# Attention scores computed in 64-row halves of the PE array, and the routing jobs moved out of their own PSUM bank

## The chip, the cores and the metric

One core of a Trainium2 chip runs the whole program. The metric is the device time of one execution in microseconds. The kernel before took 785.54, 786.74 and 788.2 us in three runs, a median of 786.74 us.

## The reference

`x` is (4, 1024, 256), the context (4, 64, 256). One block of gated cross attention is followed by a gated mixture of experts with 2 of 8 experts for each token:

```python
def _L0_xattn_ref(q, k, v, w_qs, w_ks, w_vs, w_proj, b_proj):
    qh = jnp.einsum('bld,hdk->hblk', q, w_qs)          # 16 heads of 64
    kh = jnp.einsum('bld,hdk->hblk', k, w_ks)
    vh = jnp.einsum('bld,hdk->hblk', v, w_vs)
    attn = jax.nn.softmax(jnp.einsum('hblk,hbmk->hblm', qh, kh), axis=-1)
    out = jnp.einsum('hblm,hbmk->hblk', attn, vh) * qh
    out = out.transpose(1, 2, 0, 3).reshape(q.shape[0], q.shape[1], -1)
    return out @ w_proj.T + b_proj

def _L0_ffn_ref(x, gate_w, w1, w2):                    # xt: x as 4096 rows
    logits = jnp.einsum('td,ed->te', xt, gate_w)
    w_topk, sel = jax.lax.top_k(logits, K)             # K = 2, then softmax
    combine = combine.at[jnp.arange(T)[:, None], sel].add(w_topk)
    h = jax.nn.silu(jnp.einsum('td,edf->tef', xt, w1))
    y = jnp.einsum('tef,efd->ted', h, w2)
    out = jnp.einsum('ted,te->td', y, combine)

x = x + jnp.tanh(g_xattn[0]) * _L0_xattn_ref(_layernorm(x), ctx_1024, ctx_1024, ...)
x = x + jnp.tanh(g_ffn[0]) * _L0_ffn_ref(_layernorm(x), ...)
```

## The kernel before

The program has two stages. The first, `attention`, takes the first 350 us or so; the second, `experts`, takes the rest and goes over 71 blocks of 128 token records. The change touches the first stage and a few small instructions of the second.

The 4096 tokens are cut into 8 groups of 512 (`g`, four tiles `t` of 128 tokens), and the 16 heads into 8 pairs (`p`). One step of the first stage is one pair of one group, `n = 8g + p`. Every engine runs the same list of steps, written out by hand, as a software pipeline. In step `n` TensorE (PE) issues, in this order:

- `project_q(n)`: q of the pair into the bank `q_ps`, 6 matmuls with 512 columns.
- `scores(n-1)`: for each token tile one float32 matmul. The stationary operand is q (128 rows, that is 2 heads of 64, by 128 tokens). The moving operand is `kb`, in which the keys of the two heads stand block-diagonally, with zeros elsewhere, in 128 columns. The result goes to `s_ps`, one bank.
- `transpose_probs(n-4)`: four 128x128 transposes of the probabilities into `pt_ps`.
- `probs_v(n-5)`: probabilities times v, four float32 matmuls that use a 64x64 quarter of the array each, into `ot_ps`.
- `project_out(n-6)`: the output projection, 12 matmuls with 256 columns, into `pair_ps`.
- `small_job`: at some steps one of the side jobs, all in the bank `job_ps`. They are, for the group two back, the transposes of its second LayerNorm (steps 1 and 2, `x2_transpose`), its router logits (step 2, `logits`) and its row positions (step 4, `positions`); and for the next group the transposes of its normalized input (steps 5 and 6, `x_transpose`).

VectorE (DVE) does, in each step, the maximum of the scores, the subtraction, the sum of the exponentials and its reciprocal, the product of the output with q, and the low half of a piece of the expert weights, and at given steps the LayerNorm statistics, the choice of the two experts (`choose`, steps 3 and 4) and the placing of the records (`place`, step 5). ScalarE (ACT) copies q and the transposed probabilities out of PSUM, takes the exponential, and rounds. GpSimd (POOL) normalizes the probabilities, takes the low half of the product, raises the variance to the power -1/2 (`ln_rstd`) and issues the indirect DMAs that scatter the records. Each semaphore wait names a step; there is no scheduler.

PSUM is full: `q_ps`, `s_ps`, `pt_ps` and `job_ps` take one bank each, `ot_ps` and `pair_ps` two.

Of the kernel before, what the change touches and what calls it, by code (L numbers as in the profile page):

```python
# [30 lines left out]
P = 128  # L31
# [6 lines left out]
TG = 4  # L38
# [21 lines left out]
ROUTE = 17  # L60
# [94 lines left out]
def routing_buffers(sb):  # L155

    r = Named()
    r.lg, r.lg2, r.cand, r.pos = (sb(n, [P, TG, E], F32) for n in ("lg", "lg2", "cand", "pos"))
# [34 lines left out]
def choose(nc, dve, job_ps, r, s, carry, g, c):  # L193
# [8 lines left out]
    if c == 0:  # L202
        dve.wait_ge(s.lg_mm, g + 1)
        nc.vector.tensor_copy(r.lg[:, :, :], job_ps[:, 0:TG * E].rearrange("p (t e) -> p t e", t=TG)).then_inc(s.lg_read, 1)
        dve.wait_ge(s.lg_read, g + 1)
    src = r.lg2 if c else r.lg
    link(nc.vector.tensor_reduce(r.top[:, c, :], src[:, :, :], AX.X, ALU.max), 1)
    link(nc.vector.tensor_tensor(r.cand[:, :, :], src[:, :, :], over_e(r.top[:, c, :]), ALU.is_lt), 2)
# [3 lines left out]
    if c == 0:  # L212

        link(nc.vector.scalar_tensor_tensor(r.lg2[:, :, :], r.mask[:, 0], -BIG, r.lg[:, :, :], ALU.mult, ALU.add), 6)
# [5 lines left out]
def place(nc, dve, job_ps, r, s, carry, g, slot, rec):  # L220

    done = g * ROUTE
    dve.wait_ge(s.pos_mm, g + 1)
    nc.vector.tensor_tensor(r.pos[:, :, :], job_ps[:, 0:TG * E].rearrange("p (t e) -> p t e", t=TG), carry.e_off[:, :, :],
                            ALU.add).then_inc(s.pos_read, 1)

    dve.wait_ge(s.ed_done, g + 1)
    nc.vector.tensor_scalar(r.wsum[:, :], r.edelta[:, :], 1.0, None, ALU.add).then_inc(s.route_ops, 1)
    nc.vector.tensor_reduce(r.mtiles[:, :], r.mboth[:, :, :].rearrange("p t e -> p e t"), AX.X, ALU.add).then_inc(s.route_ops, 1)
    dve.wait_ge(s.pos_read, g + 1)  # L230
    for c in range(2):
        nc.vector.tensor_tensor(r.mask[:, c], r.pos[:, :, :], r.mask[:, c], ALU.mult).then_inc(s.route_ops, 1)
    dve.wait_ge(s.route_ops, done + 13)
    nc.vector.reciprocal(r.wfirst[:, :], r.wsum[:, :]).then_inc(s.route_ops, 1)
    nc.vector.tensor_tensor(carry.seen[:, :], carry.seen[:, :], r.mtiles[:, :], ALU.add).then_inc(s.route_ops, 1)
    dve.wait_ge(s.route_ops, done + 15)
    with nc.allow_low_precision(reason="one term of each sum is not zero: a row number, exact in float32"):
        for c in range(2):
            nc.vector.tensor_reduce(slot[:, c, :], r.mask[:, c], AX.X, ALU.add)
    dve.wait_ge(s.route_ops, done + 17)  # L240
# [3 lines left out]
    for c in range(2):  # L244
        nc.vector.tensor_copy(rec[:, c, :, D].bitcast(U32), carry.tok_ids[:, :])
    nc.vector.tensor_scalar(carry.tok_ids[:, :], carry.tok_ids[:, :], float(G), None, ALU.add).then_inc(s.slots_done, 1)

def attention(nc, ctx, dram, carry, weights):
# [14 lines left out]
    def sem(name):  # L264
# [5 lines left out]
    kb = sb("kb", [P, B, NP, 2 * M], F32)  # L270
# [21 lines left out]
    smax = sb("smax", [P, 2, TG, 2], F32)  # L292
    ssub = sb("ssub", [P, 2, TG, 2, M], F32)
    ex = sb("ex", [P, 2, TG, 2 * M], F32)
    e32 = sb("e32", [P, 2, G], F32)
    esum, rinv = (sb(n, [P, 2, TG, 2], F32) for n in ("esum", "rinv"))
# [29 lines left out]
    s_ps = psum("s_ps", [P, TG, 2, M])  # L326
# [3 lines left out]
    job_ps = psum("job_ps", [P, G])  # L330
    first_banks = (s_ps[:, :, :, :].rearrange("p t h m -> p (t h m)"), pt_ps)
# [12 lines left out]
    base_set, consts_set, k_zeroed, setup_ops, tanh_done, first_rows = (sem(n) for n in (  # L344
        "base_set", "consts_set", "k_zeroed", "setup_ops", "tanh_done", "first_rows"))
    wp_hi, wp_lo, wq_hi, wq_lo, bias_hi = (sem(n) for n in ("wp_hi", "wp_lo", "wq_hi", "wq_lo", "bias_hi"))
    bias_zeroed, bias_lo = sem("bias_zeroed"), sem("bias_lo")
    k_mm, k_placed, v_mm, v_placed = (sem(n) for n in ("k_mm", "k_placed", "v_mm", "v_placed"))
# [10 lines left out]
    CONSTS = 12  # L359

    K_AT = ((0, 1, 2), (3,), (4,), (5,), (6,), (7,), (), ())
# [26 lines left out]
    def k_place(kb, p, h):  # L388

        return kb[h * DK:(h + 1) * DK, :, p, h * M:(h + 1) * M]  # L390

    def k_bank(p):
        return {1: pt_ps[:, :], 2: ot_ps[:, 1, :]}.get(p, job_ps[:, :])

    def k_batches(p, h):
        return k_bank(p)[h * DK:(h + 1) * DK, 0:B * M].rearrange("p (b m) -> p b m", m=M)
# [118 lines left out]
    def _(pe):  # L515
# [10 lines left out]
        for _ in range(24):  # L526
            nc.tensor.matmul(job_ps[:, 0:P], ident[:, :], ident[:, :], start=True, stop=True)
# [10 lines left out]
        def project_k(p):  # L538
# [3 lines left out]
            if p >= len(K_AT[0]):  # L542
                pe.wait_ge(k_placed, 2 * p)
# [17 lines left out]
        def project_q(g, p, par):  # L561
# [21 lines left out]
        def scores(b, n, p):  # L583
            pe.wait_ge(q_sb, n + 1)
            if isinstance(n, int) and n < NP:
                pe.wait_ge(k_placed, 2 * n + 2)
# [1097 lines left out]
```

## Time and profile before

| | |
|---|---|
| median of three runs | 786.74 us (785.54 to 788.2) |
| the profiled execution | 785.01 us |
| its span | 783.2 us |
| PE busy | 740.9 us (95%) |
| PE weight loads | 620.1 us (79%) |
| VectorE busy | 608.1 us (78%) |
| GpSimd busy | 426.4 us (54%) |
| ScalarE busy | 381.5 us (49%) |
| mean granted TensorE clock | 0.986 of full speed |

The profiled execution takes 1.8 us more than its span, which runs from the first to the last instruction. Matmuls are pipelined: a row's length has the way through the array in it, so what one matmul costs in a stream is the distance from its start to the start of the next, not its length.

### The profile page before, as it was taken

To read this page: it belongs to the slowest core of one execution; us is meant where nothing else is said; L and a number is where in the kernel's file an instruction comes from. 1 tells how busy PE (TensorE), PEld (TensorE's weight loads), DVE (VectorE), ACT (ScalarE), POOL (GpSimd) and SP (SyncE) were. 2 spreads that over 40 slices of the span, in tenths; PEclk is the share of its full clock that TensorE was granted. 3 is DMA by queue.
4 is the path that set the end of the run, shared out by engine and by line. 5 is a ranking of instruction groups with operands and counts; after the bars stand their busy time and mean duration, and the time that the engine had idled before them with its cause. 6 is when DMAs were issued, how large, how long until landed. Compare 5 with 4: busy or idle time off the path is not lost. (4 is left out here: it accounts for less than half of the span.)

```text
span 783.2 us, 23857 instructions
## 1 busy us (share of the span) xinstructions
PE 740.9 (95%) x8046; PEld 620.1 (79%) x8047; DVE 608.1 (78%) x1301; ACT 381.5 (49%) x675; POOL 426.4 (54%) x380
## 2 busy tenths in 40 slices
PE   7999999999999999976999998999999999999991
PEld 6677777777777776754898987999999999999991
DVE  6788889898999989894768788777777777777750
ACT  3686766766676666643254443333333333333330
POOL 3145445657575767555335767555555555545542
PEclk9999999999999999999999999999999999999996
DMA  8351534535262717133778855433333333333321
GB/s 325 115 172 72 183 115 151 193 123 195 111 214 76 270 48 264 62 110 109 237 207 241 253 117 117 68 50 47 52 49 47 53 48 47 53 49 50 52 28 21
DMA packets 93033, 93.89 MB, mean 120 GB/s; under 512 B 59296, under 2 KB 77920, under 8 KB 92576
## 3 DMA queue, kind: packets, MB, share of 16 engines
q1 hardware_dynamic: 31328, 66.02, 24.8%
q0 software_dynamic: 13392, 18.03, 13.2%
q10 hardware_dynamic: 48240, 8.87, 6.7%
q8 instruction: 44, 0.72, 0.4%
q14 instruction: 29, 0.24, 0.1%
HBM read 53.89 MB, written 37.95 MB: 117 GB/s over the span
## 5 line engine op out<-in xcount | busy, mean ns | idle before, releaser
L1368 PE MATMUL h_ps<-bx_h,w_now 128*128 128x128 f16 x2272 | 195.8, 220 | 11.5 <-DVE bx_l L1505 11.4
L1381 PE MATMUL pair_ps<-weights,ht_h 128*128 x1136 | 190.8, 273 | 2.0 <-DVE ht_l L1519 1.4
L1368 PEld LDWEIGHTS h_ps<-bx_h,w_now 128*128 128x128 f16 x2272 | 153.6, 98 | 15.7 <-DVE bx_l L1505 13.9
L1368 PE MATMUL h_ps<-bx_l,w_now 128*128 128x128 f16 x1136 | 157.0, 220 | 0.0
L1625 POOL DMA_INDIRECT out<-y,meta x71 | 148.3, 2089 | 14.9 <-issue 6.3
L1381 PE MATMUL pair_ps<-weights,ht_l 128*128 x568 | 154.8, 273 | 0.0
L1190 POOL TENSOR_TENSOR r_l<-r,r_h 128x512 f16<-128x512 f32 x64 | 74.7, 1168 | 96.4 <-ACT r_h L805 96.4
L1624 POOL TENSOR_TENSOR wait_mark<-wait_mark 128x1 f32<-128x1 f32 x71 | 43.7, 615 | 151.7 <-DMA out<-y,meta 99.3
L1381 PEld LDWEIGHTS pair_ps<-weights,ht_h 128*128 128x128 f16 x1136 | 110.1, 97 | 17.2 <-issue 2.6
L1444 ACT ACTIVATE y<-pair_ps,meta 128x256 f32<-128x256 f32 x71 | 33.7, 475 | 161.0 <-DVE meta L1500 65.8
L1517 DVE CAST ht_h<-hid 128x1024 f16<-128x1024 f32 x71 | 49.6, 699 | 80.2 <-ACT hid L1437 80.2
L1437 ACT ACTIVATE hid<-h_ps 128x1024 f32<-128x1024 f32 x71 | 72.6, 1023 | 57.1 <-PE h_ps L1368 57.0
L1519 DVE TENSOR_TENSOR ht_l<-hid,ht_h 128x1024 f16<-128x1024 f32 x71 | 87.1, 1226 | 2.4
L1368 PEld LDWEIGHTS h_ps<-bx_l,w_now 128*128 128x128 f16 x1136 | 87.9, 98 | 0.0
L1511 DVE COPY w_now<-weights 128x4096 f16 x71 | 87.0, 1225 | 0.2 <-issue 0.2
L1184 POOL TENSOR_TENSOR pn<-ex,rinv 128x512 f32<-128x512 f32 x64 | 66.5, 1039 | 37.1 <-DVE rinv L988 37.1
L589 PEld LDWEIGHTS s_ps<-kb,q 128*128 128x128 f32 x512 | 66.6, 191 | 13.6 <-issue 5.9
L589 PE MATMUL s_ps<-kb,q 128*128 128x128 f32 x512 | 68.0, 276 | 2.8 <-DVE ssub L979 2.8
L631 PE MATMUL pair_ps<-wp_h,r_h 128*128 128x256 f16 x256 | 61.3, 275 | 2.5 <-DVE x_even L1001 2.4
L805 ACT CAST r_h<-r 128x512 f16<-128x512 f32 x64 | 39.4, 616 | 46.7 <-DVE r L994 45.6
L631 PE MATMUL pair_ps<-wp_l,r_h 128*128 128x256 f16 x256 | 60.7, 273 | 0.0
L1381 PEld LDWEIGHTS pair_ps<-weights,ht_l 128*128 128x128 f16 x568 | 55.6, 98 | 5.2
(260 smaller groups left out, 1330.5 us busy)
## 6 DMA issues: line engine op xcount, KB each, us to landing
stage<-in_w SPq DMA_DIRECT2D x16, 1024.0 KB, 8.8
w_split<-split SPq DMA_DIRECT2D x14, 1024.0 KB, 6.3
weights<-w_split SPq DMA_DIRECT2D x14, 1024.0 KB
rows<-records ACTq DMA_DIRECT2D x268, 32.0 KB
xin<-in_x SPq DMA_DIRECT2D x8, 512.0 KB, 5.0
x_even<-in_x SPq DMA_DIRECT2D x4, 512.0 KB, 3.8
x_odd<-in_x SPq DMA_DIRECT2D x4, 512.0 KB, 3.6
out<-x_even SPq DMA_DIRECT2D x4, 512.0 KB, 2.7
```

Of the source, the lines that this page charges most:

```text
L589: last = nc.tensor.matmul(s_ps[:, t].rearrange("p h m -> p (h m)"), q32[:, p, t * P:(t + 1) * P], kb[:, b, p, :] if isinstance(b, int) els ...
L631: nc.tensor.matmul(pj_ps[:, t, :], r_h[:, p % 2, t * P:(t + 1) * P], wt[:, p, :], start=(p == 0 and i == 0 and t % 2 == 0), stop=False, sk ...
L1184: nc.gpsimd.tensor_tensor(pn[:, p % 2].rearrange("p h t m -> p t h m"), ex[:, p % 2].rearrange("p t (h m) -> p t h m", h=2), rinv[:, p % 2 ...
L1190: nc.gpsimd.tensor_tensor(r_l[:, p % 2, :], r32[:, p % 2, :], r_h[:, p % 2, :], ALU.subtract).then_inc(r_lo, 1)
L1368: last = nc.tensor.matmul(h_ps[r % 2][:, c, :], w1_now[:, r % 2, s, k * F + c * P:k * F + c * P + P], xt[:, r % 2, k, :], start=(j == 0 an ...
L1381: last = nc.tensor.matmul(y_ps[r % 2], ht[:, r % 2, c, :], weights_at(e, s, WN // 2 + c * D, D).rearrange("p o n -> p (o n)"), start=(c == ...
L1437: nc.scalar.activation(hid[:, r % 2], h_ps[r % 2][:, :, :], ACT.Silu, scale=1.0 / WS).then_inc(h_act, 1)
L1511: nc.vector.tensor_copy(w1_now[:, r % 2], weights[:, bass.ds(e, 1), :, 0:KD * F].rearrange("p o s n -> p (o s) n")).then_inc(w1_ready, 1)
L1517: nc.vector.tensor_copy(ht_h[:, r % 2], hid[:, r % 2]).then_inc(h_hi, 1)
L1519: nc.vector.tensor_tensor(ht_l[:, r % 2], hid[:, r % 2], ht_h[:, r % 2], ALU.subtract).then_inc(h_lo, 1)
L1624: nc.gpsimd.tensor_tensor(wait_mark[:, 1:2], wait_mark[:, 0:1], wait_mark[:, 0:1], ALU.add).then_inc(mark_set, 1)
L1625: pool.indirect_dma_start(out, bass.IndirectOffsetOnAxis(meta[:, r, 0:1].bitcast(U32), 0), y[:, r % 2, :], None, compute_op=ALU.add).then_ ...
```

## The change

1. `scores`: eight float32 matmuls in place of four. Each takes the 64 rows of one head: q's rows 0 to 63 or 64 to 127 as stationary operand (64 rows by 128 tokens), and 64 dense columns of keys as moving operand. The results of the two heads go to two different banks of `s_ps`. `kb` has no zeros any more, and the memset of it goes. The tiles `smax`, `ssub`, `ex`, `esum`, `rinv` have the head ahead of the token tile.
2. `job_ps` goes, since `s_ps` takes a second bank. Logits go to `q_ps`; the two kinds of transposes and the positions go to `pt_ps`. So PE waits, ahead of such a job, for ACT's copy of what stood in the bank (`e_sb` or `q_sb`), and ahead of the next owner for the job's reader (`job_read`, and `lg_read` in `project_q`).
3. The order on PE: `x2_transpose(.., 1)` stands before the scores, at step 2 `transpose_probs` stands behind `probs_v`, and `logits` and `x_transpose` stand before `project_out`.
4. ACT reads the logits (`read_logits`), adds 1 to the exponential of the difference (`weight_sums`), and makes the normalized input one step earlier. VectorE splits the transposed input one step earlier.
5. The row offset of an expert is in `seen` from the start, and so `place` has no addition of `e_off`; the product of both masks with the positions is one instruction that reads PSUM (`place_rows`), and the sums over them are one.
6. LayerNorm: the addition of epsilon and the product for the shift go from VectorE to GpSimd.

Core of the diff:

```diff
-    kb = sb("kb", [P, B, NP, 2 * M], F32)
+    kb = sb("kb", [P, B, NP, M], F32)
...
-    s_ps = psum("s_ps", [P, TG, 2, M])
+    s_ps = psum("s_ps", [P, 2, G])
     pt_ps = psum("pt_ps", [P, G])
     ot_ps = psum("ot_ps", [P, 2, G])
     pj_ps = carry.pair_ps
-    job_ps = psum("job_ps", [P, G])
...
+            if p == 3 and known(g, 2):
+                pe.wait_ge(routed.lg_read, g - 1)
...
         def scores(b, n, p):
             pe.wait_ge(q_sb, n + 1)
...
             after(pe, s_sub, n)
             for t in range(TG):
-                last = nc.tensor.matmul(s_ps[:, t].rearrange("p h m -> p (h m)"), q32[:, p, t * P:(t + 1) * P],
-                                        kb[:, b, p, :] if isinstance(b, int)
-                                        else kb[:, bass.ds(b, 1), p, :].rearrange("p o m -> p (o m)"),
-                                        start=True, stop=True)
+                for h in range(2):
+                    last = nc.tensor.matmul(s_ps[:, h, t * M:(t + 1) * M], q32[h * DK:(h + 1) * DK, p, t * P:(t + 1) * P],
+                                            kb[h * DK:(h + 1) * DK, b, p, :], start=True, stop=True)
             last.then_inc(s_mm, 1)
+
+        def job_read(g, p):
+
+            if known(g, 2):
+                if p == 2:
+                    pe.wait_ge(x2_copied, 2 * g - 2)
+                if p == 5:
+                    pe.wait_ge(routed.pos_read, g - 1)
+            if has_next(g) and p in (6, 7):
+                pe.wait_ge(xt_lo, 2 * g + p - 3)
...
+        def job_before_output(g, k, p, n):
+
+            if p == 2 and known(g, 2):
+                pe.wait_ge(q_sb, n + 1)
+                logits(g - 2)
+            if p in (5, 6) and has_next(g):
+                pe.wait_ge(e_sb, n - 3)
+                x_transpose(g + 1, p - 5, pt_ps)
+
+        def job_behind_output(g, k, p, n):
...
             project_q(g, p, k)
+            if p == 2 and known(g, 2):
+                pe.wait_ge(x2_copied, 2 * g - 3)
+                x2_transpose(g - 2, k, 1)
...
             if pairs_back >= 1:
                 scores(back(1)[0], n - 1, back(1)[2])
-            if p == 2 and known(g, 2):
-                pe.wait_ge(x2_copied, 2 * g - 3)
-                x2_transpose(g - 2, k, 1)
-            if pairs_back >= 4:
+            probs_late = p == 2 and known(g, 2)
+            if pairs_back >= 4 and not probs_late:
                 transpose_probs(n - 4, back(4)[2])
...
             if pairs_back >= 5:
                 probs_v(back(5)[0], n - 5, back(5)[2])
+            if probs_late:
+                transpose_probs(n - 4, back(4)[2])
+            job_before_output(g, k, p, n)
             if pairs_back >= 6:
                 project_out(back(6)[1], n - 6, back(6)[2])
-            small_job(g, k, p)
+            job_behind_output(g, k, p, n)
...
-        nc.vector.memset(kb[:].rearrange("p b n m -> p (b n m)").bitcast(U32), 0).then_inc(k_zeroed, 1)
...
         def ln_rstd(i, g, ops, done):
 
+            pool.wait_ge(ops, 3 * g + 2)
+            nc.gpsimd.tensor_scalar(vare[:, i, :], mv[:, i, :, 1], EPS, None, ALU.add).then_inc(ops, 1)
+            nc.gpsimd.tensor_scalar(shift[:, i, :], mv[:, i, :, 0], -1.0, None, ALU.mult)
             pool.wait_ge(ops, 3 * g + 3)
             nc.gpsimd.tensor_tensor(rstd[:, i, :], vare[:, i, :], minus_half[:, :], ALU.pow).then_inc(done, 1)
+
+        def ln_shift(i, g, made, done):
+
+            pool.wait_ge(made, g + 1)
+            nc.gpsimd.tensor_tensor(shift[:, i, :], shift[:, i, :], rstd[:, i, :], ALU.mult).then_inc(done, 1)
```

What PE issues at step 2 of group 2, in the kernel before, from `project_q` on (`x` counts the matmuls in a row; `s_ps` are the scores, `pt_ps` the transposed probabilities, `ot_ps` the product with v, `q_ps<-xt..` the projection of q):

```order
L579 MATMUL q_ps<-xt_h,wq_l 128x512 x2
L589 MATMUL s_ps<-kb,q 128x128 x4
L645 MATMUL job_ps<-ident,rec_even 128x128 x4
L600 MATMUL pt_ps<-ident,pn 128x128 x4
L615 MATMUL ot_ps<-e,vb 64x256 x4
L631 MATMUL pair_ps<-wp_h,r_h 128x256
```

And in the changed kernel at the same place:

```order
L586 MATMUL q_ps<-xt_h,wq_l 128x512 x2
L666 MATMUL pt_ps<-ident,rec_even 128x128 x4
L597 MATMUL s_ps<-kb,q 128x64 x8
L636 MATMUL ot_ps<-e,vb 64x256 x4
L620 MATMUL pt_ps<-ident,pn 128x128 x4
L178 MATMUL q_ps<-gate_t,x2t 128x8 x8
L652 MATMUL pair_ps<-wp_h,r_h 128x256
```

The scores are eight matmuls with 64 columns, they stand next to the product with v, and transposes and logits come between that and the output projection. At every other step the order around the scores is the old one, here step 3 of group 2 in the changed kernel:

```order
L586 MATMUL q_ps<-xt_h,wq_l 128x512 x2
L597 MATMUL s_ps<-kb,q 128x64 x8
L620 MATMUL pt_ps<-ident,pn 128x128 x4
L636 MATMUL ot_ps<-e,vb 64x256 x4
L652 MATMUL pair_ps<-wp_h,r_h 128x256
```

So a group of 64-row matmuls now stands between the projection of q and the transposes, both of which use all 128 rows.

## Rows read from the trace of the kernel before

**Rows 1.** Section 1 of the page: busy us, share of the span.

```profile
PE 740.9 (95%) x8046; PEld 620.1 (79%) x8047; DVE 608.1 (78%) x1301; ACT 381.5 (49%) x675; POOL 426.4 (54%) x380
```

**Rows 2.** Busy time by stretch, each one group (start:end, length, then engines).

```profile
core 0: us, PE busy (x) PEld busy (x) DVE busy (x) ACT busy (x) POOL busy (x), PEclk, DMA share, GB/s
176.10:218.40 42.30, 41.91 (x356) 30.77 (x355) 38.95 (x103) 29.20 (x54) 27.62 (x27) 1.00 0.47 164
```

**Rows 3.** The view of waits, 70 to 345 us: total, times, longest.

```profile
POOL r_l L1190 <- ACT r_h L805: 78.7, 51, 3.7
...
PEld pair_ps L631 <- issue: 22.5, 52, 2.9
...
PEld ot_ps L615 <- issue: 8.8, 52, 0.2
...
PE s_ps L589 <- DVE ssub L979: 1.9, 6, 0.8
```

**Rows 4.** PE's timeline of one step: start, length, line, operation, shapes, count.

```profile
223.51 0.59 PE L579 MATMUL q_ps<-xt_h,wq_h 128*128 128x512 f16 x2
223.94 0.59 PE L579 MATMUL q_ps<-xt_l,wq_h 128*128 128x512 f16 x2
224.38 0.59 PE L579 MATMUL q_ps<-xt_h,wq_l 128*128 128x512 f16 x2
224.81 1.05 PE L589 MATMUL s_ps<-kb,q 128*128 128x128 f32 x8
225.70 0.60 PE L600 MATMUL pt_ps<-ident,pn 128*128 128x128 f32 x4
226.23 0.66 PE L615 MATMUL ot_ps<-e,vb 64*64 64x256 f32 x8
226.82 0.28 PE L631 MATMUL pair_ps<-wp_h,r_h 128*128 128x256 f16 x1
226.94 0.27 PE L631 MATMUL pair_ps<-wp_l,r_h 128*128 128x256 f16 x1
```

**Rows 5.** The same timeline cut narrower: last transpose, second pass of `ot_ps`, second loads.

```profile
226.03 0.27 PE L600 MATMUL pt_ps<-ident,pn 128*128 128x128 f32 x1
...
226.50 0.40 PE L615 MATMUL ot_ps<-e,vb 64*64 64x256 f32 x4
...
226.28 0.15 PEld L615 LDWEIGHTS ot_ps<-e,vb 64*64 64x64 f32 x4
```

**Rows 6.** PE timeline at the logits: loads, matmuls, and the next matmul.

```profile
233.94 1.75 PEld L177 LDWEIGHTS job_ps<-gate_t,x2t 128*128 128x128 f32 x15
...
234.04 1.85 PE L177 MATMUL job_ps<-gate_t,x2t 128*128 128x8 f32 x16
235.75 0.59 PE L579 MATMUL q_ps<-xt_h,wq_h 128*128 128x512 f16 x2
```

**Rows 7.** PE timeline: transposes that PE starts from rest.

```profile
228.49 0.66 PE L645 MATMUL job_ps<-ident,rec_odd 128*128 128x128 f32 x4 [0.18 <-ACT rec_odd L822]
228.98 0.38 PE L579 MATMUL q_ps<-xt_h,wq_h 128*128 128x512 f16 x1
```

**Rows 8.** ACT and PE timeline at step 5, around the copy of the probabilities.

```profile
248.18 0.59 ACT L794 COPY e<-pt_ps 128x512 f32<-128x512 f32 x1 [0.73 <-PE pt_ps L600]
...
248.67 0.28 PE L631 MATMUL pair_ps<-wp_h,r_h 128*128 128x256 f16 x1
```

**Rows 9.** Groups by line, 70 to 348 us: busy, mean ns.

```profile
L204 DVE COPY lg<-job_ps 128x32 f32<-128x32 f32 x6 | 1.1, 192 | 2.8 <-PE job_ps L177 2.8
L228 DVE TENSOR_SCALAR wsum<-edelta 128x4 f32<-128x4 f32 x6 | 2.8, 459 | 0.0
L232 DVE TENSOR_TENSOR mask<-pos,mask 128x32 f32<-128x32 f32 x12 | 6.6, 587 | 0.0
L929 DVE SCALAR_TENSOR_TENSOR shift<-mv,rstd 128x4 f32<-128x4 f32 x6 | 2.6, 437 | 0.0
...
L1163 POOL TENSOR_TENSOR rstd<-vare,minus_half 128x4 f32<-128x4 f32 x12 | 12.4, 1034 | 6.6 <-DVE vare L1016 6.6
L1198 POOL TENSOR_TENSOR wait_mark<-wait_mark 128x1 f32<-128x1 f32 x6 | 1.2, 195 | 6.7 <-DVE tok_ids L246 6.7
```

More of the change, by code:

```diff
@@ L217, in choose, with place_rows, place @@
         nc.vector.tensor_tensor(r.mboth[:, :, :], r.mask[:, 0], r.mask[:, 1], ALU.add).then_inc(s.m_done, 1)
-def place(nc, dve, job_ps, r, s, carry, g, slot, rec):
-    done = g * ROUTE
[L223 to L228, printed above, removed]
+def place_rows(nc, dve, pos_ps, r, s, g):
+    dve.wait_ge(s.pos_mm, g + 1)
+    nc.vector.tensor_tensor(r.mask[:, :, :, :], r.mask[:, :, :, :],
+                            pos_ps[:, 0:TG * E].rearrange("p (t e) -> p t e", t=TG).unsqueeze(1).broadcast_to([P, 2, TG, E]),
+                            ALU.mult).then_inc(s.pos_read, 1)
+def place(nc, dve, r, s, carry, g, slot, rec):
+    done = g * ROUTE
     nc.vector.tensor_reduce(r.mtiles[:, :], r.mboth[:, :, :].rearrange("p t e -> p e t"), AX.X, ALU.add).then_inc(s.route_ops, 1)
     dve.wait_ge(s.pos_read, g + 1)
-    for c in range(2):
-        nc.vector.tensor_tensor(r.mask[:, c], r.pos[:, :, :], r.mask[:, c], ALU.mult).then_inc(s.route_ops, 1)
-    dve.wait_ge(s.route_ops, done + 13)
+    with nc.allow_low_precision(reason="one term of each sum is not zero: a row number, exact in float32"):
+        nc.vector.tensor_reduce(slot[:, :, :], r.mask[:, :, :, :], AX.X, ALU.add)
+    dve.wait_ge(s.ed_done, 2 * g + 2)
     nc.vector.reciprocal(r.wfirst[:, :], r.wsum[:, :]).then_inc(s.route_ops, 1)
+    nc.vector.tensor_copy(rec[:, :, :, D].bitcast(U32), carry.tok_ids[:, :].unsqueeze(1).broadcast_to([P, 2, TG]))
+    dve.wait_ge(s.route_ops, done + 12)
     nc.vector.tensor_tensor(carry.seen[:, :], carry.seen[:, :], r.mtiles[:, :], ALU.add).then_inc(s.route_ops, 1)
[L236 to L240, printed above, removed]
+    dve.wait_ge(s.route_ops, done + 14)
     nc.vector.tensor_copy(carry.seen_h[:, :], carry.seen[:, :])
@@ L810, in x2_copy, with read_logits @@
                 after(act, routed.lg_mm, g)
-            nc.scalar.copy(x2t[:, k, :], job_ps[:, :]).then_inc(x2_copied, 1)
-        def exp_delta(g):
-            act.wait_ge(routed.top_done, g + 1)
-            nc.scalar.activation(route.edelta[:, :], route.delta[:, :], ACT.Exp).then_inc(routed.ed_done, 1)
+            nc.scalar.copy(x2t[:, k, :], pt_ps[:, :]).then_inc(x2_copied, 1)
+        def read_logits(g):
+            act.wait_ge(routed.lg_mm, g + 1)
+            tiles = TG + 1 if isinstance(g, int) and g == EARLY else TG
+            nc.scalar.copy(route.lg[:, 0:tiles, :], q_ps[:, 0:tiles * E].rearrange("p (t e) -> p t e", e=E)).then_inc(routed.lg_read, 1)
         def ln2_apply(g, par, scattered, tiles=range(TG)):
@@ L860, in step @@
                 place_v(p - 1)
-            if pairs_back >= 2:
+            if pairs_back >= 2 and not probs_late:
                 exps(n - 2, (p - 2) % NP)
+            if p in (5, 6) and has_next(g):
+                split_x(g + 1, 1 - k, p - 5, pt_ps)
             if p == 0 and known(g, 2):
@@ L867, in step @@
                 ln2_apply(g - 2, k, 0, range(TG // 2, TG))
+            if p == 3 and has_next(g) and not first:
+                ln1_apply(g + 1, 1 - k, range(TG // 2))
             if p == 4 and has_next(g):
-                ln1_apply(g + 1, 1 - k, range(TG if first else TG // 2))
-            if p == 5 and has_next(g) and not first:
-                ln1_apply(g + 1, 1 - k, range(TG // 2, TG))
+                ln1_apply(g + 1, 1 - k, range(0 if first else TG // 2, TG))
             for i in pieces(g, p):
@@ L919, in ln1_moments @@
             after(dve, xn_done, g)
-            nc.vector.memset(vare[:, 0, :], EPS)
             for t in range(TG):
@@ L1062, in step @@
             first = isinstance(g, int) and g == 0
+            if p == 5 and known(g, 2):
+                place_rows(nc, dve, pt_ps, route, routed, g - 2)
             if p == 6 and known(g, 1):
@@ L1091, in step @@
                 times_q(n - 5, (p - 5) % NP)
+            if p in (5, 6) and has_next(g):
+                split_x(g + 1, 1 - k, p - 5, pt_ps)
             for i in pieces(g, p):
```

178 lines of the change are left out of this document (83 added, 95 removed).

## The prediction

> **What bounds the kernel now.** I read the page's first section, then the busy times cut into the groups of the first stage, then the waits, then PE's timeline of single steps. The page [rows 1] has PE busy for 95% of the span, VectorE for 78%. The shares are means over two stages, and only the first is changed, so the stretch of one group counts: of 42.30 us PE is busy 41.91 and VectorE 38.95 [rows 2]. The reader is to see that VectorE is near full too, and then ask who waits. In 275 us of the first stage PE waited for VectorE 1.9 us, all in front of the scores [rows 3]; POOL's wait of 78.7 us for `r_h` is idle time of an engine that nobody waits for. So PE's own stream sets the time. It is best read from starts. One plain step [rows 4] is q from 223.51, scores from 224.81, transposes from 225.70, the product with v from 226.23, the output projection from 226.82, whose 12 matmuls start 0.11 apart: 4.62 us in all. The scores cost 225.70 - 224.81 = 0.89 us of it, or 0.111 for each of eight passes.
>
> **Scores in halves.** The change halves the columns that are streamed, from 128 to 64 for each pass, and doubles the passes, which are to run two at a time, one on each half of the rows. The question is whether columns set the 0.89 us. The logits show that they don't. There the stationary operand is the same kind, 128 columns of float32, and only 8 columns are streamed, and yet 16 passes take from 234.04 to 235.75, 0.107 us for each, the loads 15 in 1.75 us [rows 6]. So 0.11 us is the price of loading 128 columns of float32 weights, and it is paid for each pass however little is streamed. In the changed kernel each half still loads 128 columns (the tokens) eight times. In the best case, both halves side by side, that is again 8 x 0.112 = 0.89 us. The gain from fewer columns is nothing.
>
> What is added is what PE does when it goes from 128-row work to 64-row work and back. `probs_v` shows it. The transposes start 0.11 apart, the last at 226.03 [rows 5], so it is through at 226.14; the product starts at 226.23, 0.09 later. The second pass starts at 226.50, 0.27 behind the first, of which 256 float32 columns are 0.21 (twice the 0.107 that 128 columns of the scores can take at most); the remaining 0.05 is the first load, which nothing hides, and it agrees with the second loads 0.05 behind the first [rows 5]. The second pass is through at 226.71 and the projection starts at 226.82, 0.1 later. The loads of `ot_ps` and `pair_ps` stand in the waits as "issue" [rows 3]: PE waits there for nothing but itself. So each passage costs 0.09 us and bares the first load behind it.
>
> The rule that bears on it is in the Trainium skill, TensorEngine Tiling (Array Packing), Key Properties: changing the tiling mode drains the engine. The 0.09 us on either side of `probs_v` agree; without the rule one would add nothing for the passages, which is a rival below.
>
> For a plain step: into the scores 0.09; eight loads of 0.112, the first bare, and the last pass's 64 columns behind the last load, 0.90 + 0.05 = 0.95; out 0.09; and the transposes' first load, bare. That last price is seen where four transposes start from rest [rows 7]: 0.49 to the next start, against 4 x 0.109, so 0.05. Sum 1.18 to 1.19 against 0.89; I take +0.30 us. At step 2 of six groups scores and `probs_v` stand side by side, and one passage of the old two falls: I take +0.20 there. Together 58 x 0.30 + 6 x 0.20 = 18.6 us. All of it is on PE, which waits for nobody, so it is paid in full.
>
> Bounds of it: below, a 64-row load could take half as long (the 64x64 load takes 0.05, but it halves rows and columns both, so the rows do not say which counts). Then the scores are 0.09 + 8 x 0.056 + 0.05 + 0.09 + 0.05 = 0.73, or -0.15 for each step. Above, the two halves' loads could follow one another, 16 x 0.112: +1.19. I take the middle because four quarter loads start within the 0.05 us of one another [rows 5], which says that different tiles load at once.
>
> On rows against columns the Trainium skill has a rule, in TensorE: Matmul & The Clock Gate, LDWEIGHTS: the time of a load is its columns over 1.2 GHz, and a 32x128 load takes as long as a 128x128. By it the lower bound falls away, and the 0.107 us of [rows 6] is what it gives for 128 columns; no row shows a 64x128 load.
>
> **Jobs in shared banks.** `x_transpose` at steps 5 and 6 now waits for ACT's copy of `pt_ps`. In the old step 5 that copy runs from 248.18 to 248.77 while `probs_v` ends and the projection starts at 248.67 [rows 8]. With 0.1 from ACT's end to PE's start it is 0.2 late, twice in each of 7 groups: +2.8 us. Bounds: nothing, if ACT's copy comes in the shade of the longer step, and 0.6 each (a whole copy) or +8. The other new waits are covered: the logits' reader on ACT has the projection in front of its user (12 x 0.11 = 1.3 us); `pos_read` is VectorE's first instruction of step 5, and PE has q and scores (over 2 us) before it; the split of x for the transposes of steps 6 and 7 follows the same VectorE list that releases the next scores, and ends 1.4 us before PE gets there, by the lengths of the old rows. If VectorE were 1.5 us later at step 5, that cover would be gone.
>
> **VectorE and GpSimd.** VectorE loses, for each group, the copy of the logits (0.19), `wsum` (0.46), two mask products of 0.59 for one short one, a shift of 0.44 [rows 9] and smaller ones, some 3 us of 39. It was not the bound, so this buys the wait that was there: 1.9 us [rows 3], and it would go anyway as PE's step gets longer. GpSimd gets three small instructions in each LayerNorm; the nearest row is 0.20 for `wait_mark` [rows 9]. With two semaphore passages that makes the chain of the power (1.03) about 0.9 us longer. Covered: POOL stood 78.7 us waiting for `r_h` [rows 3], about 1.5 us in each step. The memset of `kb` falls at the start, beside transfers on which the first projection depends: nothing either way. In the second stage a handful of small instructions go in two routings beside 71 blocks on PE: nothing.
>
> **Sum.** 785.0 (the profiled execution) + 18.6 + 2.8 - 1.9 = 804.5 us. That execution lies 1.7 us under the median of the runs; I add half of it, 805.
>
> **Rivals.**
> 1. *Cheap half loads.* A load of half the rows takes half the time, or the halves' work shrinks in another way, so that two-way packing pays. For it: the 0.05 us of the quarter loads. Against: that load has half the columns too. -0.15 x 58, -0.25 x 6, + 0.9 for the waits = -9.3: 776 us, faster. It decides as soon as a load falls under 0.075 us, where the halves' eight loads make up for the passages. The Trainium skill has a table that would have this, TensorEngine Tiling (Array Packing), Theoretical Speedup: up to 2x where a dimension is 64 or less. It speaks of the array's time, which the logits show not to bind here.
> 2. *No passage price.* Only column tiles, not row halves, cost 0.09. Then the loads alone bind, as before, and only the waits count, +0.9: 786 to 787 us, no change. Against: the gap is on both sides, into and out of, and nothing in the rows ties it to columns.
> 3. *The halves take turns.* If the passes of the two halves are issued one behind another and do not overlap, add 8 x 0.112 x 64 = 57 us: 862 us. For it: all work of a pair of halves is in one in-order queue. Against: `probs_v`, whose four tiles start together.
>
> **Chances.** Forecast 0.60, rival 1 0.15, rival 2 0.12, rival 3 (with part ways to it) 0.13. The likeliest case alone has 798 to 813: PE's passages between 0.07 and 0.12, the waits between 0 and 8. The range takes in rivals 1 and 2: 774 to 814. A measurement of this kernel tells 0.3% (2.4 us) from no change. Faster: rival 1 and a little of rival 2, 0.17. Same: most of rival 2, 0.09. Slower: the rest, 0.74.
>
> **What would show it.** In the profile of the changed kernel: the start of the scores 0.09 later behind the last q matmul than the 0.217 that such matmuls start apart; eight pairs of loads about 0.11 apart, the two of a pair within 0.02; scores to transposes about 1.05 us; two more "issue" idles in each step on the load engine; a plain step of 4.9 us in place of 4.63; a group of about 45 us. `x_transpose` would wait 0.2 us for `e`. The forecast is wrong if the loads of a half come less than 0.08 apart, if the transposes follow the scores without a gap, or if PE is seen waiting for VectorE or POOL for more than 1 us in a group.

## The result and the profile after

The changed kernel takes 804.13 us (median of four runs, 800.38 to 806.92) against 786.14 us for the kernel before (four runs, 785.37 to 788.2). The ratio is 1.0219, with a 95% interval of 1.0191 to 1.0247. The kernel is slower, clear of the noise. The forecast was 805 us. The profiled execution took 803.35 us with a span of 801.6 us, against 785.01 and 783.2.

The first section of the page, to be held against [rows 1]:

```profile
PE 759.1 (95%) x8558; PEld 618.8 (77%) x8559; DVE 596.5 (74%) x1208; ACT 383.6 (48%) x685; POOL 438.4 (55%) x422
```

Busy time in one group (start:end, length, then the engines), which answers to [rows 2]:

```profile
core 0: us, PE busy (x) PEld busy (x) DVE busy (x) ACT busy (x) POOL busy (x), PEclk, DMA share, GB/s
185.30:229.90 44.60, 44.17 (x421) 30.71 (x419) 37.84 (x91) 29.64 (x56) 29.72 (x34) 1.00 0.46 155
```

A group takes 44.60 us in place of 42.30, and PE is still busy nearly all of it, though it computes less. VectorE has 1.1 us less to do and idles more. In the view of waits, 70 to 360 us (who waits, for whom: total, times, longest), these lines stand against [rows 3]:

```profile
PEld s_ps L597 <- issue: 20.5, 52, 0.4
PEld pair_ps L652 <- issue: 15.1, 34, 2.4
PEld ot_ps L636 <- issue: 7.7, 46, 0.2
PEld pt_ps L527 <- ACT e L817: 6.4, 12, 0.5
```

New is that the weight loads stand idle in front of the scores at every step, 52 times 0.4 us, which is put down to nobody (before it was six times, 4.6 us in all), and that they wait for ACT's copy `e` in front of `x_transpose`, 12 times 0.5 us. Gone is PE's wait for VectorE's `ssub`. The same step as in [rows 4], PE's timeline:

```profile
235.69 0.60 PE L586 MATMUL q_ps<-xt_h,wq_l 128*128 128x512 f16 x2
236.21 1.11 PE L597 MATMUL s_ps<-kb,q 64*128 64x64 f32 x16
237.25 0.66 PE L620 MATMUL pt_ps<-ident,pn 128*128 128x128 f32 x4
237.84 0.66 PE L636 MATMUL ot_ps<-e,vb 64*64 64x256 f32 x8
238.43 0.28 PE L652 MATMUL pair_ps<-wp_h,r_h 128*128 128x256 f16 x1
```

And the rows of PE's weight loads (PEld), all sixteen loads and then the piece of them up to 236.34:

```profile
236.21 0.97 PEld L597 LDWEIGHTS s_ps<-kb,q 64*128 64x128 f32 x16 [0.42 <-issue]
...
236.21 0.30 PEld L597 LDWEIGHTS s_ps<-kb,q 64*128 64x128 f32 x4 [0.42 <-issue]
```

Four loads have started within 0.13 us (two pairs, one 0.11 behind the other), and sixteen loads take 0.97 us to the end of the last: the halves do load side by side, and each pair costs as much as one load of all rows did. The scores take 237.25 - 236.21 = 1.04 us from start to start, against 0.89. The two q matmuls before them take 0.52 in place of 0.43, and the transposes 0.59 in place of 0.53. Together 1.04 + 0.52 + 0.59 - 0.89 - 0.43 - 0.53 = 0.30 us.

### The profile page after: what moved, and what is told of

Read it like the earlier page. It is cut to its first block and busy times, and to the rows that moved or that the text cites. A ratio compares the mean times of both kernels' runs of the same rounds, so it can differ in the third digit from the quotient of the medians.

```text
span 801.6 us, 24863 instructions
## 1 busy us (share of the span) xinstructions
PE 759.1 (95%) x8558; PEld 618.8 (77%) x8559; DVE 596.5 (74%) x1208; ACT 383.6 (48%) x685; POOL 438.4 (55%) x422
## 5 line engine op out<-in xcount | busy, mean ns | idle before, releaser
L1652 POOL DMA_INDIRECT out<-y,meta x71 | 154.4, 2175 | 15.4 <-issue 7.6
L1212 POOL TENSOR_TENSOR r_l<-r,r_h 128x512 f16<-128x512 f32 x64 | 76.6, 1196 | 104.5 <-ACT r_h L828 104.4
L1405 PEld LDWEIGHTS pair_ps<-weights,ht_h 128*128 128x128 f16 x1136 | 110.2, 97 | 18.4 <-issue 3.7
L1651 POOL TENSOR_TENSOR wait_mark<-wait_mark 128x1 f32<-128x1 f32 x71 | 34.4, 485 | 155.6 <-DMA out<-y,meta 99.3
L597 PEld LDWEIGHTS s_ps<-kb,q 64*128 64x128 f32 x1024 | 62.1, 187 | 25.2 <-issue 25.2
L597 PE MATMUL s_ps<-kb,q 64*128 64x64 f32 x1024 | 71.0, 278 | 0.0
L817 ACT COPY e<-pt_ps 128x512 f32<-128x512 f32 x64 | 37.4, 585 | 60.4 <-PE pt_ps L620 60.4
L993 DVE TENSOR_REDUCE smax<-s_ps 128x8 f32<-128x512 f32 x64 | 43.2, 674 | 22.1 <-PE s_ps L597 22.0
```

The lines of the kernel that those rows point to most:

```text
L597: last = nc.tensor.matmul(s_ps[:, h, t * M:(t + 1) * M], q32[h * DK:(h + 1) * DK, p, t * P:(t + 1) * P], kb[h * DK:(h + 1) * DK, b, p, :], ...
L993: nc.vector.tensor_reduce(smax[:, p % 2], scores_of(), AX.X, ALU.max).then_inc(s_max, 1)
L1212: nc.gpsimd.tensor_tensor(r_l[:, p % 2, :], r32[:, p % 2, :], r_h[:, p % 2, :], ALU.subtract).then_inc(r_lo, 1)
L1405: last = nc.tensor.matmul(y_ps[r % 2], ht[:, r % 2, c, :], weights_at(e, s, WN // 2 + c * D, D).rearrange("p o n -> p (o n)"), start=(c == ...
L1652: pool.indirect_dma_start(out, bass.IndirectOffsetOnAxis(meta[:, r, 0:1].bitcast(U32), 0), y[:, r % 2, :], None, compute_op=ALU.add).then_ ...
```

## The experiments

All nine are edits of the changed kernel. The ratio behind each is to the kernel before, timed on the same chip, with its 95% interval; the time behind a ratio is the ratio times 786.14 us. The group times are of the profiled execution, from one projection of q to the same one eight steps on, in groups 3 to 6, where they repeat to 0.03 us (e2 apart, as told there); the times of whole runs spread by about 1%, so the group decides where a few us matter. Groups and steps are counted from 0. A step's time is the distance between the first q matmuls of two steps in PE's timeline.

**e1, scores on all rows again.**

```diff
             for t in range(TG):
-                for h in range(2):
-                    last = nc.tensor.matmul(s_ps[:, h, t * M:(t + 1) * M], q32[h * DK:(h + 1) * DK, p, t * P:(t + 1) * P],
-                                            kb[h * DK:(h + 1) * DK, b, p, :], start=True, stop=True)
+                last = nc.tensor.matmul(s_ps[:, 0, t * P:(t + 1) * P], q32[:, p, t * P:(t + 1) * P],
+                                        kb[:, b, p, :], start=True, stop=True)
```

> The changed kernel with one part undone: the scores are again four float32 matmuls on all 128 rows with block-diagonal keys (and the memset of the keys is back); the shared banks, the new order and the smaller LayerNorm and routing instructions stay. Theory (loads of 128 columns bind, and each passage between 128-row and 64-row work costs 0.09 us and a bare load): the 18.6 us of the scores go and the job waits (+2.8) and the vanished VectorE wait (-1.9) stay, so 786 us, a plain step of 4.63 us, no issue idle before the scores. Rival (the halves are innocent, the new waits and the order of the jobs cost the time): stays at 800 us or more. Rival (a loaded VectorE was hidden by the longer step): PE waits for VectorE in front of the scores again, 2 us in all, 788.

Ratio 1.0041 (1.0012 to 1.0069), which is 789 us. PE's timeline of a plain step:

```profile
229.28 0.59 PE L586 MATMUL q_ps<-xt_h,wq_l 128*128 128x512 f16 x2
229.72 1.05 PE L596 MATMUL s_ps<-kb,q 128*128 128x128 f32 x8
230.61 0.60 PE L619 MATMUL pt_ps<-ident,pn 128*128 128x128 f32 x4
231.14 0.66 PE L635 MATMUL ot_ps<-e,vb 64*64 64x256 f32 x8
```

The starts are those of [rows 4] again, 0.44, 0.89, 0.53. The group takes 42.41 us, so the halves alone account for 2.2 of the 2.3 us by which a group grew. PE did not wait for VectorE's `ssub` again: VectorE's smaller list had bought that. The whole run is 3 us over the expectation. Its groups leave no room for that in the middle; its first group took 45.3 us against 41.6 before. Part of this is the clock of this one execution: step 6 took 6.89 us there against 5.36 in later groups. The stretch 40 to 52 us of e1 and of the kernel before (the third figure from the end is the mean granted clock, as a share of 2.4 GHz):

```profile
40.00:52.00 12.00, 10.15 (x65) 6.45 (x63) 8.23 (x15) 9.29 (x18) 4.11 (x4) 0.86 0.68 177
```

```profile
40.00:52.00 12.00, 11.32 (x96) 8.39 (x94) 10.44 (x20) 10.65 (x22) 5.20 (x5) 1.00 0.78 221
```

The block-diagonal keys take two copies for each pair here, done by one engine, but e7 has the same copies and its first group took 42.24 us. So the copies are not shown to cost anything; where the rest of the 3 us comes from is open.

**e2, one head after the other.**

```diff
-            for t in range(TG):
-                for h in range(2):
+            for h in range(2):
+                for t in range(TG):
```

> The changed kernel with the two loops of the scores exchanged: all four token tiles of head 0, then all four of head 1, so that neighbours in PE's queue lie in the same half of the rows. If the halves overlap because neighbours in the queue are on different rows, this order takes turns: 0.9 us more in each of 64 steps, 860 us, and two loads of a pair of halves are never seen together. If PE's queue looks far enough ahead to start the other half early, nothing changes: 804 us. Halfway, with the last pass of head 0 beside the first of head 1 alone, 855.

Ratio 1.0641 (1.0564 to 1.0717), 837 us: between the two outcomes, and not where I had put the halfway case. The groups take 48.55 and 50.2 us by turns; in the longer ones the mean granted clock was 0.97, in the others 1.00. PE's timeline:

```profile
239.69 0.60 PE L586 MATMUL q_ps<-xt_h,wq_l 128*128 128x512 f16 x2
240.22 1.60 PE L597 MATMUL s_ps<-kb,q 64*128 64x64 f32 x16
241.75 0.66 PE L620 MATMUL pt_ps<-ident,pn 128*128 128x128 f32 x4
```

The scores take 1.53 us, 0.49 more than alternating. Cut at 240.70, 0.48 us behind the start, the load engine's timeline has only five loads, where alternating halves would have had ten:

```profile
240.22 0.63 PEld L597 LDWEIGHTS s_ps<-kb,q 64*128 64x128 f32 x5 [0.42 <-issue]
```

The single records say that head 1's first pass starts at 240.72, beside head 0's fifth, and that at the end head 1 works alone for its last five. So in this order work on the free half begins only when four of head 0's eight passes are left; whether a count of passes, or something else, sets that point was not tested. Rival 3 of the prediction (the halves take turns) is real in this order, half way, and the alternation of the loop is what avoids it.

**e3, scores beside the product with v.**

```diff
-            if pairs_back >= 1:
-                scores(back(1)[0], n - 1, back(1)[2])
             probs_late = p == 2 and known(g, 2)
             if pairs_back >= 4 and not probs_late:
                 transpose_probs(n - 4, back(4)[2])
+            if pairs_back >= 1:
+                scores(back(1)[0], n - 1, back(1)[2])
```

> The changed kernel with the transposes of the probabilities ahead of the scores at every step, so that the scores and the product with v, both on parts of the array, stand side by side: one passage fewer. Theory: 0.10 us less in each of 58 steps (what the third price in the sum, +0.20 in place of +0.30, said of step 2), 5.8 us, and the wait of x_transpose for ACT's copy (0.2 twice in a group, 2.8 us) is covered by the scores behind which it now stands: 796 us. Rival (going from 64x128 to 64x64 tiles is dearer than to 128x128, or the transposes now wait for their bank's readers at steps 5 to 7): 804 or more, with PE waiting for xt_l or mask before the transposes.

Ratio 1.0119 (1.0044 to 1.0194), 795.5 us, a group of 43.15 us. PE's timeline:

```profile
220.14 0.59 PE L586 MATMUL q_ps<-xt_h,wq_l 128*128 128x512 f16 x2
220.57 0.60 PE L620 MATMUL pt_ps<-ident,pn 128*128 128x128 f32 x4
221.10 1.11 PE L597 MATMUL s_ps<-kb,q 64*128 64x64 f32 x16
222.14 0.66 PE L636 MATMUL ot_ps<-e,vb 64*64 64x256 f32 x8
222.73 0.28 PE L652 MATMUL pair_ps<-wp_h,r_h 128*128 128x256 f16 x1
```

From the q matmuls to the projection 2.59 us, against 238.43 - 235.69 = 2.74: 0.15 less. The transposes follow q without a gap, so a passage (0.09) and the transposes' bare load (0.05) have gone. From the halves to the quarters of `probs_v` there is still a passage (1.04 us from scores to `ot_ps`, as to the transposes before): both are partial, but not the same tiling. I had said 0.10, for I had taken step 2's figure, in which another bare load comes back. Of the rival's signs one is there: at step 5 PE now waits for VectorE's `mask`, and that step takes 6.15 us, no less than the 6.09 of the changed kernel.

**e4, twice the columns.**

```diff
-                                            kb[h * DK:(h + 1) * DK, b, p, :], start=True, stop=True)
+                                            keys.unsqueeze(1).broadcast_to([DK, 2, M]), start=True, stop=True)
```

> The changed kernel with twice the columns streamed in each pass of the scores: the 64 keys of the head are streamed two times (128 columns), the second copy goes to columns of the bank that nobody reads. Loads, passes and passages are the same. Theory (loads bind, 0.112 us for each pass, whatever is streamed): only the last pass's second 64 columns show, 0.05 us in each of 64 steps, +3.4 us, 807 us. Rival (the streamed columns bind): eight passes are 0.05 us longer each, +0.43 in each step, +27 us, 831 us.

Ratio 1.0262 (1.0191 to 1.0333), 807 us. PE's timeline:

```profile
235.02 0.59 PE L586 MATMUL q_ps<-xt_h,wq_l 128*128 128x512 f16 x2
235.54 1.16 PE L598 MATMUL s_ps<-kb,q 64*128 64x128 f32 x16
236.64 0.66 PE L621 MATMUL pt_ps<-ident,pn 128*128 128x128 f32 x4
```

The scores take 1.10 us in place of 1.04, for double the streamed columns. I take the 0.05 for the last pass, behind which no load is left. So the columns that the change saves cost nothing in halves, and by [rows 6] (8 columns, 0.107 us a pass, against 0.111 for 128) next to nothing in full rows.

**e5, quarters.** The tokens of a tile are halved too, so that a stationary operand is 64 by 64.

```diff
             for t in range(TG):
-                for h in range(2):
-                    last = nc.tensor.matmul(s_ps[:, h, t * M:(t + 1) * M], q32[h * DK:(h + 1) * DK, p, t * P:(t + 1) * P],
-                                            kb[h * DK:(h + 1) * DK, b, p, :], start=True, stop=True)
+                for u in range(2):
+                    for h in range(2):
+                        last = nc.tensor.matmul(s_ps[u * 64:(u + 1) * 64, h, t * M:(t + 1) * M],
+                                                q32[h * DK:(h + 1) * DK, p, t * P + u * 64:t * P + (u + 1) * 64],
+                                                kb[h * DK:(h + 1) * DK, b, p, :], start=True, stop=True)
```

> The changed kernel with the scores in quarters of the array: each float32 matmul takes the 64 rows of one head and only 64 of the 128 tokens as stationary columns, four such side by side for a token tile, 64 key columns streamed as before. Same place in the order. Theory (a load costs its columns, 0.112 us for 128 and 0.056 for 64, and tiles side by side load at once): eight rounds of 0.056 in place of 0.112, 0.45 us less in each of 64 steps, 28.8 us: 775 us, a plain step of 4.48 us. Rival (the load costs by something else than columns, rows or issue): 804, no change against the changed kernel. Rival (VectorE, busy 37.8 us in each group, becomes the bound): a group of over 41 us with PE waiting for ssub.

Ratio 0.9977 (0.9946 to 1.0007), 784 us. PE's timeline:

```profile
225.19 0.59 PE L586 MATMUL q_ps<-xt_h,wq_l 128*128 128x512 f16 x2
225.71 0.69 PE L598 MATMUL s_ps<-kb,q 64*64 64x64 f32 x32
226.34 0.66 PE L622 MATMUL pt_ps<-ident,pn 128*128 128x128 f32 x4
```

The scores take 0.63 us in place of 1.04: 0.41 less, where I had said 0.45; thirty-two passes in eight rounds, which start 0.058 apart. A plain step is 4.52 us. The mechanism is shown: half the columns to load, half the price. The whole is 9 us over what I had expected. The group is 41.75 us and not 41.0, since at step 0 (4.88) PE waits for GpSimd's `r_l` and at step 5 for VectorE's `mask`; that is about 5 us in seven groups. It is over the 41 us of the rival, but no wait for `ssub` is seen. The remainder lies outside these groups, and the clock has a part in it: step 6 of the first group took 6.79 us against 5.24 later, with a mean granted clock of 0.86 from 40 to 52 us, where the changed kernel had 1.00. In its first 30 us too this execution had PE at the lower clock level (1.2 GHz) for a while, as the kernel before had and the changed one had not. By the mean clocks that is worth about 0.09 x 18 = 1.6 us to the changed one there, but not over the whole execution, where the mean clock was 0.987 for the changed kernel, 0.986 for the kernel before and 0.981 for e5. The stretch 12 to 30 us of e5, of the kernel before and of the changed kernel, one after the other:

```profile
12.00:30.00 18.00, 16.36 (x117) 10.53 (x118) 9.10 (x20) 7.21 (x15) 1.00 (x2) 0.91 0.69 266
```

```profile
12.00:30.00 18.00, 16.61 (x70) 10.50 (x71) 11.46 (x26) 8.77 (x18) 0.94 (x1) 0.91 0.67 248
```

```profile
12.00:30.00 18.00, 16.70 (x90) 10.87 (x91) 9.53 (x21) 7.39 (x16) 1.50 (x1) 1.00 0.65 248
```

**e6, quarters beside the product with v.** The edits of e5 and e3 together.

> Quarters as in the run before, and the transposes ahead of the scores, so that scores and product with v are neighbours in one 64x64 tiling. Theory: no passage and no bare load between them; against a plain step of 4.78 us with halves side by side, 0.45 less for the loads, 0.14 less for the passage: 4.2 us. PE's own work of a group is then 38.4 us against VectorE's 37.8, so the two are level and I expect PE to wait for VectorE some 1 us in each group: a group of 39 to 40 us, 768 us in all, under the kernel before by 2.5%. Rival (VectorE binds hard, its short stalls and ACT's chain add up): a group of 42 us, 785, no gain. Rival (no saving from one tiling): 4.33 us, 771.

Ratio 0.9879 (0.9839 to 0.9919), 777 us: this version beats both kernels, the kernel before by 1.2%. PE's timeline of a plain step:

```profile
192.88 0.59 PE L586 MATMUL q_ps<-xt_h,wq_l 128*128 128x512 f16 x2
193.31 0.60 PE L622 MATMUL pt_ps<-ident,pn 128*128 128x128 f32 x4
193.84 0.69 PE L598 MATMUL s_ps<-kb,q 64*64 64x64 f32 x32
194.36 0.61 PE L638 MATMUL ot_ps<-e,vb 64*64 64x256 f32 x8
```

The scores cost 0.52 us up to the start of `ot_ps`, no passage stands between them, and the plain step is 4.21 us, as expected. But the group is 40.92 us, not 39 to 40, and the total 9 us over what I had said. The waits, 70 to 340 us:

```profile
PE pt_ps L622 <- DVE mask L222: 6.9, 6, 2.6
PEld pair_ps L660 <- POOL r_l L1214: 6.1, 6, 1.3
...
PEld pair_ps L654 <- ACT r_h L830: 3.4, 6, 1.4
```

PE now waits at step 5 for VectorE's `mask`, and at step 0 for `r_h` and `r_l`, which follow VectorE's `r`. So the list on VectorE looks like the new limit; e8 puts that to the test.

**e7, rows as before and an own bank.**

```diff
             if p in (5, 6) and has_next(g):
-                pe.wait_ge(e_sb, n - 3)
-                x_transpose(g + 1, p - 5, pt_ps)
+                if p == 6:
+                    pe.wait_ge(xt_lo, 2 * g + 3)
+                x_transpose(g + 1, p - 5, s_ps[:, 1, :])
```

> The kernel with the scores on all 128 rows again (the run e1), which leaves the second bank of s_ps free, and in it the transposes of the next group's normalized input: they wait for no copy of the probabilities (e_sb), and the transposes of the probabilities at steps 6 and 7 wait for no reader of theirs. All else as in e1. Theory (the shared bank costs 0.2 us at steps 5 and 6): step 5 and 6 go from 5.80 and 5.36 us to 5.61 and 5.11, 0.44 in each of 7 groups, 3 us less than e1. Rival (the extra time of steps 5 and 6 is the new order or the readers on VectorE, not the wait for ACT's copy): the same as e1.

Ratio 1.0007 (0.9981 to 1.0033), 787 us. Steps 5 and 6 fell from 5.80 and 5.36 us to 5.65 and 5.20, 0.31 in place of 0.44, so the shared bank did cost; the other 0.13 did not come from it. But the group stayed at 42.40 us: at step 0 (4.96 us in place of 4.66) PE waits for `r_l` instead. The whole run is a little faster than e1, but their intervals overlap and the groups are equal, so that it came from the bank is not shown.

**e8, a lighter VectorE.** From here on the base is e6. The low halves of the weights are left out.

```diff
-            nc.vector.scalar_tensor_tensor(dst[:, 1, c], stage[:, c], WS, dst[:, 0, c], ALU.mult, ALU.subtract).then_inc(split_lo, 1)
+            nc.vector.memset(dst[:, 1, c].bitcast(U32), 0).then_inc(split_lo, 1)
```

> The run e6 (quarters, side by side) with VectorE lightened: the low halves of the expert weights are left out and set to zero by a memset, 0.2 us in place of 0.69, eight times in a group, so the result is less exact; the same instructions and semaphores otherwise. Theory (in e6 VectorE, 37.7 us busy of a 40.9 us group, took back 2.5 us of the gain that PE's own stream would give): the group falls to PE's own 38.4 us, 7 x 2.5 = 17 us less than e6, and the waits for mask, the idle time at step 0 and those for r_l go. Rival (ACT's and GpSimd's chain or the jobs' order hold PE up): 40.5 us or more in a group, within 3 us of e6.

Ratio 0.9809 (0.9775 to 0.9842), 771 us, 5.5 us less than e6. The two intervals just overlap; the groups decide. The group (the stretch of e6, and then of e8):

```profile
171.14:212.06 40.92, 39.09 (x549) 26.86 (x546) 37.74 (x92) 29.47 (x56) 30.33 (x33) 1.00 0.51 174
```

```profile
170.18:209.89 39.71, 39.12 (x548) 26.87 (x546) 35.66 (x91) 29.45 (x56) 29.08 (x34) 1.00 0.51 171
```

Of the 2.5 us by which e6 lies over PE's own 38.4, 1.2 went. VectorE is shown to hold about half of the surplus; at steps 2, 5 and 6 PE still waits, for ACT's copies of `x2t` and of `e` and for `mask`. VectorE's busy time fell by 2.1 us only, from 37.74 to 35.66, which is less than the 3.9 us that the expectation's figures make (eight times 0.69 - 0.2). The rows by form say where it stayed, e8's memset first, then one small instruction in e6 and in e8:

```profile
L1041 DVE MEMSET split<- 128x256 uint32 x8 | 2.2, 272 | 0.9 <-ACT split L865 0.8
L207 DVE TENSOR_TENSOR cand<-lg,top 128x32 f32<-128x32 f32 x2 | 0.5, 256 | 0.1
L207 DVE TENSOR_TENSOR cand<-lg,top 128x32 f32<-128x32 f32 x2 | 1.3, 642 | 0.1
```

The memset took 0.27 us and not 0.2, and small instructions that nobody had changed came out longer, this one by 0.4 us each time. What lengthens them is not shown.

**e9, the place of one VectorE instruction.**

```diff
-            if p == 5 and known(g, 2):
-                place_rows(nc, dve, pt_ps, route, routed, g - 2)
...
+            if p == 4 and known(g, 2):
+                place_rows(nc, dve, pt_ps, route, routed, g - 2)
             for i in pieces(g, p):
                 expert_lo(g, i)
```

> The run e6 with one VectorE instruction moved: place_rows, for which the transposes of step 5 wait (0.85 to 1.1 us in each group in e6), stands ahead of the low half of the weights at step 4 instead of behind it (0.69 us). Theory: the wait at step 5 falls by 0.6 us in 6 groups, 3.6 us less than e6, if VectorE does not wait for the positions in turn; a ratio to the kernel before of 0.984. Rival (VectorE's whole list is the bound of the group, and the wait comes back at step 0): the same as e6, 0.988.

Ratio 0.9924 (0.99 to 0.9948), 780 us. The wait for `mask` went from 6.9 to 1.5 us, step 5 from 6.25 to 5.77, and steps 6 and 7 from 4.78 and 4.37 to 5.10 and 4.53. The group is 40.92 us, to the hundredth that of e6. The rival is right in that nothing is gained: the wait moves. It does not come back at step 0, as the rival had it (5.18 us, as in e6), but at steps 6 and 7. The ratio of the whole run is 0.4% over that of e6, with the groups equal. The intervals overlap, so it is not shown to be slower, and the clock differs the same way. The profiled execution of e9 had a mean granted clock of 0.976, that of e6 0.984, and its first step alone took 7.03 us against 5.43, at a mean clock of 0.83 against 1.00 from 10 to 20 us. That is 1.6 of the 4.0 us between the two executions.

## Why the prediction was right, step by step

*Loads and not columns bind the scores.* Right. Doubling the columns cost 0.05 us in a step (e4), halving the loaded columns gave 0.41 (e5), halving the rows gave nothing. [rows 6] had it: passes with 8 columns were as dear, at 0.107 us, as passes with 128, at 0.111. The prediction took 0.107 us as the most that 128 streamed columns can take; its rows of the scores allow 0.111, which would leave the bare load a little less than 0.05.

*A passage costs 0.09 us and bares the first load.* Right. From the last q matmuls to the scores it grew by 0.09 us, from the scores to `ot_ps` by 0.21, the second passage and the bare loads. The plain step is 4.93 us against 4.63, +0.30 as forecast; step 2 grew by 0.19 against +0.20. If all 64 steps grew as those of the middle groups did, that makes 58 x 0.30 + 6 x 0.19 = 18.5 us, against 18.6. Of the two more "issue" idles in each step that were to show it, the view has one, before the scores; before the transposes the load starts with the first matmul, at 237.25, without such an idle time on record.

*The two rules cited.* A change from halves to quarters costs a passage as well (e3), quarters beside quarters none (e6); with that the rule of the Trainium skill, TensorEngine Tiling (Array Packing), Key Properties, that a change of mode drains the engine, holds in this case. Pairs of 64x128 loads start 0.11 us apart, as 128x128 loads do; that is what the Trainium skill, TensorE: Matmul & The Clock Gate, LDWEIGHTS, says of rows.

*Jobs in shared banks, +2.8 us.* Right in size, by a sum that was in part another. Steps 5 and 6 grew by 0.48 and 0.55 us, 0.18 and 0.25 over the plain 0.30, 3.0 us in seven groups. At step 5 ACT's copy ends at 261.52 and `x_transpose` starts at 261.58, as the copy's and PE's rows show:

```profile
260.94 0.58 ACT L817 COPY e<-pt_ps 128x512 f32<-128x512 f32 x1 [0.66 <-PE pt_ps L620]
...
261.58 0.75 PE L527 MATMUL pt_ps<-ident,xn 128*128 128x128 f32 x4
262.16 0.27 PE L652 MATMUL pair_ps<-wp_h,r_h 128*128 128x256 f16 x1
```

It was not free-standing, though: with the scores on all rows e7 took 0.31 us of it away and got the time back as another wait. In the changed kernel it is paid, I think, because PE's own stream is long enough to cover everything else; that kernel was not run with a bank of its own. The other new waits were covered in the middle groups, as said, but not in the last one. There the transposes of step 5 followed the scores 2.61 us behind their start in place of 1.04:

```profile
348.52 1.11 PE L597 MATMUL s_ps<-kb,q 64*128 64x64 f32 x16
351.13 0.63 PE L620 MATMUL pt_ps<-ident,pn 128*128 128x128 f32 x4 [1.51 <-DVE mask L222]
```

The prediction would call itself wrong if PE waited for VectorE for more than 1 us in a group; this is one group of eight, and 1.5 us that it had at nothing.

*VectorE's wait goes, -1.9 us.* Right: step 0 shrank from 5.08 to 4.93 us while PE's work in it grew by 0.30, so 0.45 in each of five groups. The reading of [rows 3] that went with it, that all of PE's waiting for VectorE stood in front of the scores, left out one line of that view, a single wait in the last group:

```profile
PE pair_ps L631 <- DVE x_even L1001: 2.4, 1, 2.4
```

It is 1.9 us in the changed kernel and changes little. VectorE's list got shorter by 1.1 us in a group and not by "some 3". The instructions named did go, but others that the change leaves alone came out longer, in the group of [rows 2] and in the same one after:

```profile
L209 DVE SCALAR_TENSOR_TENSOR cand<-cand,iota_e 128x32 f32<-128x32 f32 x2 | 0.4, 193 | 0.1
L208 DVE SCALAR_TENSOR_TENSOR cand<-cand,iota_e 128x32 f32<-128x32 f32 x2 | 1.9, 928 | 0.1
```

What lengthens them is not shown, and no term of the sum hung on it.

*Nothing from GpSimd's LayerNorm steps and from the start.* At step 3 GpSimd's longer chain held nobody (4.93 us). A small miss is step 1, 0.06 us over the plain growth in six groups, which I had not seen; and PE's first projection starts 0.7 us earlier (11.33 us in place of 12.03). That the memset of the keys is gone is not shown to be the cause: e5 has no such memset either and started at 12.22 us.

*The sum.* The span of the profiled execution grew by 18.4 us, where the terms of the sum make 19.5. That they meet to about 1 us is in part luck. The first group grew by 1.9 us only, because its first step took 5.43 us in place of 6.79, at a mean granted clock of 1.00 from 10 to 20 us in place of 0.83, and the start gave 0.7; the last group's wait for `mask` cost 1.5. None of these was in the sum. Nor was a part of the change that its list leaves out: the projections of the keys in the first group stand two to a step at steps 1 and 2, where they stood one to a step up to step 5; those two steps took 5.97 us each in place of 4.77, and step 4 took 4.64 in place of 5.21.

*Rivals.* Cheap half loads: refuted by the pairs of loads 0.11 apart. No passage price: refuted by the gap. Halves in turns: refuted for this order, and half true for the other (e2).

## What to carry to other kernels

Before splitting a matmul over parts of the array, ask which of its two prices binds, the load of the stationary operand or the streamed columns, by a row with the same load and few columns. Only the one that binds is worth halving, and here that meant cutting the tokens too, and not the rows alone; cutting the tokens and leaving the rows whole was not run. Then count the changes of tiling in the loop: here each cost about 0.09 us and showed the first load behind it, so pieces of one tiling belong side by side, with neighbours in the queue on different tiles. Once PE is relieved, read the next bound before tuning waits: with VectorE at 92% of the period (e6) a wait that was removed came back at another step (e9). And before a few us of a whole run are explained, compare the granted clocks of the same stretch.

## What the runs showed of the hardware that was not expected

Work for a free half of the rows starts only when four passes of the other half are left: with all four token tiles of one head in front, the scores take 1.53 us, alternating 1.04 (e2). A passage is also paid between two partial tilings, 64x128 and 64x64 (e3). And quarters, four passes side by side, come 0.058 us a round (e5). The small VectorE instruction `cand<-cand,iota_e` takes 0.19 us in one kernel and 0.93 in another that does not change it.
